# Residuals of two feed-forward stages and a graph layer: added in natural layout on VectorE instead of by identity matmuls on TensorE

**Profile.** The page is one execution under the profiler, slowest core; times in us unless marked ns, Lnnn a source line. Parts: engine busy times, 40 slices in busy tenths (PEclk is TensorE's granted clock), DMA queues, the critical chain, the costliest instruction groups (busy, mean ns, idle before and its releaser), DMA issues. The chain is left out here.

```text
span 1352.5 us, 23502 instructions
## 1 busy us (share of the span) xinstructions
PE 1191.9 (88%) x7244; PEld 600.9 (44%) x7244; DVE 983.0 (73%) x2170; ACT 758.1 (56%) x1129; POOL 696.7 (52%) x464
## 2 busy tenths in 40 slices
PE   5599999999999999999999856999659999999995
PEld 2123233333323332333233314777536677677674
DVE  2588888888988888888888824555247777878762
ACT  2356675666666666656675524555246657557551
POOL 4257666676676676667766335555102233333342
PEclk9999999999999999999999977999879999999998
DMA  4815536534752555265435013222132232222210
GB/s 108 147 40 101 97 89 112 85 93 86 132 86 83 96 103 96 88 109 91 99 76 85 17 35 95 93 79 71 52 114 96 81 94 86 92 93 75 81 47 24
DMA packets 88186, 115.82 MB, mean 86 GB/s; under 512 B 9664, under 2 KB 61248, under 8 KB 88128
## 3 DMA queue, kind: packets, MB, share of 16 engines
q1 hardware_dynamic: 88128, 115.12, 38.0%
HBM read 81.54 MB, written 33.55 MB: 85 GB/s over the span
## 5 line engine op out<-in xcount | busy, mean ns | idle before, releaser
L295 POOL TENSOR_TENSOR masked_f<-probs_f,maskT_f 128x1024 f32<-128x1024 f32 x128 | 309.2, 2420 | 221.9 <-ACT probs_f L389 190.9
L484 DVE TENSOR_REDUCE row_max_f<-nat_ps_f 128x1 f32<-128x512 f32 x512 | 325.5, 681 | 70.5 <-PE nat_ps_f L675 68.8
L389 ACT ACTIVATE probs_f<-st_ps_f 128x1024 f32<-128x1024 f32 x256 | 251.3, 1023 | 91.4 <-PE st_ps_f L688 90.2
L515 DVE TENSOR_TENSOR masked_f<-probs_f,maskT_f 128x1024 f32<-128x1024 f32 x128 | 232.8, 1819 | 5.6 <-issue 3.3
L675 PE MATMUL nat_ps_f<-k_stack_f,q_stack_f 96*128 96x512 bf16 x512 | 174.1, 399 | 56.0 <-DVE row_max_f L484 34.7
L675 PEld LDWEIGHTS nat_ps_f<-k_stack_f,q_stack_f 96*128 96x128 bf16 x512 | 40.1, 98 | 243.6 <-DVE row_max_f L484 171.9
L705 PE MATMUL out_ps_f<-masked_f,v_stat_f 128*32 128x512 f32 x1024 | 142.9, 608 | 2.1 <-POOL masked_f L295 2.0
L705 PE MATMUL out_ps_f<-probs_f,v_stat_f 128*32 128x512 f32 x1024 | 139.6, 618 | 0.5
L688 PE MATMUL st_ps_f<-q_stack_f,k_stack_f 99*128 99x512 bf16 x512 | 134.4, 381 | 0.4
L277 POOL TENSOR_SCALAR adj_is_f<-adj_in_f 128x512 bf16<-128x512 int32 x64 | 124.2, 1942 | 4.9 <-DMA adj_in_f<-in_adj 4.9
L1598 DVE SCALAR_TENSOR_TENSOR g_tm<-g_a_ps,g_col,g_a 128x512 f32<-128x512 f32 x128 | 86.9, 742 | 25.4 <-ACT g_col L1424 17.2
(11 more groups left out here) (140 smaller groups left out, 1940.1 us busy)
## 6 DMA issues: line engine op xcount, KB each, us to landing
adj_in_f<-in_adj SPq DMA_DIRECT2D x16, 1024.0 KB, 5.6
g_neg<-neg SPq DMA_DIRECT2D x32, 512.0 KB, 3.4
part<-qk_part_f SPq DMA_DIRECT2D x16, 768.0 KB, 3.3
q_stack_f<-part SPq DMA_DIRECT2D x96, 128.0 KB, 6.4
k_stack_f<-part SPq DMA_DIRECT2D x96, 128.0 KB, 7.1
neg<-neg_out_f SPq DMA_DIRECT2D x16, 512.0 KB, 10.8
x_in_f<-in_x SPq DMA_DIRECT2D x16, 256.0 KB, 2.9
attn<-attn_sb_f SPq DMA_DIRECT2D x16, 256.0 KB, 2.1
```

The lines of the kernel that those rows point to most:

```text
L295: nc.gpsimd.tensor_tensor(masked[:, u % 2, 2:4, :], probs[:, u % 2, 2:4, :], maskT[p][:, 0, u % CH, :].rearrange("p (a n) -> p a n", a=1). ...
L389: nc.scalar.activation(probs[:, u % 2, 2 * pair:2 * pair + 2, :], st_ps[:, 2 * pair:2 * pair + 2, :], ACT.Exp, scale=SCALE).then_inc(exp_d ...
L484: nc.vector.tensor_reduce(row_max[:, g, k // 2, c:c + 1], nat_ps[:, j, :], AX_X, ALU.max).then_inc(nat_used, 1)
L515: nc.vector.tensor_tensor(masked[:, slot, 2 * pair:2 * pair + 2, :], probs[:, u % 2, 2 * pair:2 * pair + 2, :], maskT[p][:, r, u % CH, :]. ...
```

**Timings so far.**

- median of 3 runs (lowest to highest): 1346.38 us (1343.1 to 1350.6)
- profiled execution: time / span: 1354.29 us / 1352.5 us
- mean granted clock of TensorE: 0.964
- busy: PE / PEld / DVE / ACT / POOL: 1191.9 / 600.9 / 983.0 / 758.1 / 696.7 us
- stretch 845 to 965 us (tail): PE busy, granted clock: 120.00 of 120 us, 1.00
- stretch 1050 to 1310 us (graph encoder): PE / DVE / ACT / POOL busy: 256.35 / 200.46 / 161.54 / 87.36 of 260 us
- identity matmuls: L1144, L1532, L1563: 128 records each, 275 ns each

**Task.**

```python
# layer 0, for x (16, 512, 128) and adj (16, 512, 512)
attn_out = masked_attention(src, adj) @ Wo + bo
x = _ln(src + attn_out, g1, beta1)
ff = gelu(x @ W1 + b1) @ W2 + b2
h = _ln(x + ff, g2, beta2)
# layer 1
residual = h
h = _gat(h, adj, W1, a1)                      # graph attention, twice
h = _gat(h, adj, W2, a2)
h = _ln(residual + h, g_ln1, b_ln1)
ff = relu(h @ w_ff1 + b_ff1) @ w_ff2 + b_ff2
return _ln(h + ff, g_ln2, b_ln2)
# _ln(x, g, b) = (x - mean) * rsqrt(var + 1e-5) * g + b, over the last axis
```

**Patch.** In the tail, GpSimd makes y_res = z1 * g1 + (beta1 + b2) from the natural rows, and VectorE adds it to the feed-forward's product in PSUM and puts y_sum into SBUF; statistics and normalising then read y_sum. The addition of x_bo and attn_in goes from GpSimd to VectorE. z1 and z2 get two buffers each, and z2 is stored to DRAM beside h. In the graph encoder, GpSimd makes h_res = z * g2 + beta2 from the stored z, and y_res from z1; VectorE adds both to PSUM. The identity matmuls and the second output of ScalarE (t_yT_b2, g_yT_b) are gone. The vectors of LayerNorm and b2 are also loaded as rows, broadcast to the 128 partitions.

```diff
@@ encoder_tail
+                sp.dma_start(z_dram[n], z2[p][:]).then_inc(z2_stored[p], 16)
...
+            for rows, vec in ((g1_rows, g1), (beta1_rows, beta1), (b2_rows, b2)):
+                sp.dma_start(rows[:], vec.partition_broadcast(P)).then_inc(rows_in, 16)
@@ gpsimd
-                nc.gpsimd.tensor_tensor(res[:], x_bo[:], attn_in[p][:], ALU.add).then_inc(res_ready, 1)
+            def make_residual(n, p):
+                pool.wait_ge(z1_ready, n + 1)
+                if not (isinstance(n, int) and n < 2):
+                    pool.wait_ge(y_summed, n - 1)
+                nc.gpsimd.tensor_tensor(y_res[p][:], z1[p][:], g1_rows[:]...broadcast_to([P, CH, D]),
+                                        ALU.mult).then_inc(z1_scaled, 1)
+                pool.wait_ge(z1_scaled, n + 1)
+                nc.gpsimd.tensor_tensor(y_res[p][:], y_res[p][:], c_rows[:]...broadcast_to([P, CH, D]),
+                                        ALU.add).then_inc(y_res_ready, 1)
             def step(b, p, m, f1=True, f2=True, b1=True, b2=True, b3=True):
                 if b2:
                     add_inputs(b + 2, p, m + 1)
                     norm1.take_root(pool, b + 2)
                 if f1:
                     norm2.take_root(pool, b - 1)
+                if b1:
+                    make_residual(b + 1, 1 - p)
@@ scalar
-                nc.scalar.activation(yT_b2[p][:], z1_ps[:], ACT.Identity, scale=cols[:, 0:1], bias=beta1_b2[:, 0:1])...
@@ tensor
-                    last = nc.tensor.matmul(y_ps[p][:, c, :], yT_b2[p][:, c * P:(c + 1) * P], ident_f[:], start=False, stop=True)
@@ vector
+                nc.vector.tensor_tensor(res[:], x_bo[:], attn_in[p][:], ALU.add).then_inc(res_ready, 1)
...
-                norm2.take_stats(dve, n, y_ps[p], z2_ready)
+                nc.vector.tensor_tensor(y_sum[:], y_ps[p][:], y_res[p][:], ALU.add).then_inc(y_summed, 1)
+                dve.wait_ge(y_summed, n + 1)
+                norm2.take_stats(dve, n, y_sum, z2_ready)
@@ gat_encoder
-                sp.dma_start(hR[:], h_dram[n]).then_inc(hR_loaded, 16)
+                sp.dma_start(z_in[:], z_dram[n]).then_inc(z_loaded, 16)
@@ gpsimd
             def step(b, f1=True, f2=True, b1=True, b2=True, b3=True):
                 if f1:
                     norm1.take_root(pool, b - 1)
                 scale_wh(b, 1)
+                if f1:
+                    shift_residual(b)          # h_res = z_scaled + b0_rows
+                if b1:
+                    scale_residual(b + 1)      # z_scaled = z_in * g0_rows
+                if f1:
+                    scale_first(b - 1)         # z1_scaled = z1 * g1_rows
                 if f2:
                     norm2.take_root(pool, b - 2)
+                if f1:
+                    shift_first(b - 1)         # y_res = z1_scaled + c_rows
+                if f2:
                     affine(b - 2)
                 if b2:
                     scale_wh(b + 2, 0)
@@ scalar
-                for dst, bias in ((yT, cols[:, 1:2]), (yT_b, b_ln1_ff2[:, 0:1])):
-                    nc.scalar.activation(dst[:], o_flat, ACT.Identity, scale=cols[:, 0:1], bias=bias).then_inc(yT_ready, 1)
+                nc.scalar.activation(yT[:], o_flat, ACT.Identity, scale=cols[:, 0:1], bias=cols[:, 1:2]).then_inc(yT_ready, 1)
@@ tensor
-                    last = nc.tensor.matmul(o_ps[:, i, :], hR[:, i * P:(i + 1) * P], ident_f[:], start=False, stop=True)
...
-                    last = nc.tensor.matmul(y_ps[:, i, :], yT_b[:, i * P:(i + 1) * P], ident_f[:], start=False, stop=True)
@@ vector
-                norm1.take_stats(dve, n, o_ps, z1_ready)
+                nc.vector.tensor_tensor(o_sum[:], o_ps[:], h_res[:], ALU.add).then_inc(o_summed, 1)
+                dve.wait_ge(o_summed, n + 1)
+                norm1.take_stats(dve, n, o_sum, z1_ready)
...
-                norm2.take_stats(dve, n, y_ps, z2_ready)
+                nc.vector.tensor_tensor(y_sum[:], y_ps[:], y_res[:], ALU.add).then_inc(y_summed, 1)
+                dve.wait_ge(y_summed, n + 1)
+                norm2.take_stats(dve, n, y_sum, z2_ready)
```

More of the change, by code:

```diff
@@ L956, in encoder_tail @@
         bo_rows = sb("t_bo", [P, D])
-        cols = sb("t_cols", [P, 5])
+        cols = sb("t_cols", [P, 4])
         b1_col = sb("t_b1", [P, FC])
-        beta1_b2 = sb("t_beta1_b2", [P, 1])
+        g1_rows, beta1_rows, b2_rows = sb("t_g1_rows", [P, D]), sb("t_beta1_rows", [P, D]), sb("t_b2_rows", [P, D])
+        c_rows = sb("t_c_rows", [P, D])
         x_in = [sb(f"t_x{p}", [P, CH, D]) for p in range(2)]
@@ L963, in encoder_tail @@
         res = sb("t_res", [P, CH, D])
-        z1, z2 = sb("t_z1", [P, CH, D]), sb("t_z2", [P, CH, D])
+        z1 = [sb(f"t_z1{p}", [P, CH, D]) for p in range(2)]
+        z2 = [sb(f"t_z2{p}", [P, CH, D]) for p in range(2)]
+        y_res = [sb(f"t_y_res{p}", [P, CH, D]) for p in range(2)]
+        y_sum = sb("t_y_sum", [P, CH, D])
         yT = sb("t_yT", [P, N])
-        yT_b2 = [sb(f"t_yT_b2{p}", [P, N]) for p in range(2)]
         gT = [sb(f"t_gT{p}", [P, FC, N]) for p in range(2)]
@@ L1022, in _ @@
                 sp.sem_inc(h_stored[p], 16)
+                sp.sem_inc(z2_stored[p], 16)
             with nc.allow_non_contiguous_dma(reason="columns of biases"):
-                for k, vec in enumerate((g1, beta1, g2, beta2, b2)):
+                for k, vec in enumerate((g1, beta1, g2, beta2)):
                     sp.dma_start(cols[:, k:k + 1], vec.rearrange("(p a) -> p a", a=1)).then_inc(w_in, 16)
                 sp.dma_start(b1_col[:], b1.rearrange("(f p) -> p f", p=P)).then_inc(w_in, 16)
+            for rows, vec in ((g1_rows, g1), (beta1_rows, beta1), (b2_rows, b2)):
+                sp.dma_start(rows[:], vec.partition_broadcast(P)).then_inc(rows_in, 16)
             feed_forward_loads(sp, w1_sb, w2_sb, W1, W2, w_in)
@@ L1043, in _ @@
                 after(h_stored[p], 16 * (B // 2 + 1))
+                after(z2_stored[p], 16 * (B // 2 + 1))
         @block.gpsimd
@@ L1057, in add_inputs @@
                                         ALU.add).then_inc(x_bo_ready, 1)
-                pool.wait_ge(x_bo_ready, n + 1)
-                if not (isinstance(n, int) and n == 0):
-                    pool.wait_ge(z1_ready, n)
-                nc.gpsimd.tensor_tensor(res[:], x_bo[:], attn_in[p][:], ALU.add).then_inc(res_ready, 1)
+            def make_residual(n, p):
+                pool.wait_ge(z1_ready, n + 1)
+                if not (isinstance(n, int) and n < 2):
+                    pool.wait_ge(y_summed, n - 1)
+                nc.gpsimd.tensor_tensor(y_res[p][:], z1[p][:], g1_rows[:].rearrange("p (a d) -> p a d", a=1).broadcast_to([P, CH, D]),
+                                        ALU.mult).then_inc(z1_scaled, 1)
+                pool.wait_ge(z1_scaled, n + 1)
+                nc.gpsimd.tensor_tensor(y_res[p][:], y_res[p][:], c_rows[:].rearrange("p (a d) -> p a d", a=1).broadcast_to([P, CH, D]),
+                                        ALU.add).then_inc(y_res_ready, 1)
             add_inputs(0, 0, 0)
-            pool.wait_ge(w_in, 16 * 8)
-            nc.gpsimd.tensor_tensor(beta1_b2[:], cols[:, 1:2], cols[:, 4:5], ALU.add).then_inc(bias_ready, 1)
+            add_inputs(1, 1, 0)
             pool.wait_ge(half_ready, 1)
             norm1.take_root(pool, 0)
-            add_inputs(1, 1, 0)
             norm1.take_root(pool, 1)
+            pool.wait_ge(rows_in, 16 * 3)
+            nc.gpsimd.tensor_tensor(c_rows[:], beta1_rows[:], b2_rows[:], ALU.add).then_inc(bias_ready, 1)
+            pool.wait_ge(bias_ready, 1)
+            make_residual(0, 0)
             def step(b, p, m, f1=True, f2=True, b1=True, b2=True, b3=True):
@@ L1081, in _, with take_y @@
         def _(act):
-            act.wait_ge(bias_ready, 1)
-            def take_y(n, p):
+            act.wait_ge(w_in, 16 * 7)
+            def take_y(n):
                 act.wait_ge(z1_turned, n + 1)
@@ L1108, in step @@
                 if b1:
-                    take_y(b + 1, 1 - p)
+                    take_y(b + 1)
                 if f2:
@@ L1121, in turn, with turn_z1, turn_z2 @@
                 last.then_inc(done, 1)
-            def turn_z1(n):
+            def turn_z1(n, p):
                 pe.wait_ge(z1_ready, n + 1)
                 if not (isinstance(n, int) and n == 0):
-                    pe.wait_ge(yT_b2_ready, n)
-                turn(z1, z1_ps, z1_turned)
-            def turn_z2(n):
+                    pe.wait_ge(yT_ready, n)
+                turn(z1[p], z1_ps, z1_turned)
+            def turn_z2(n, p):
                 pe.wait_ge(z2_ready, n + 1)
@@ L1132, in turn_z2 @@
                     pe.wait_ge(h_ready, n)
-                turn(z2, z2_ps, z2_turned)
+                turn(z2[p], z2_ps, z2_turned)
             def ff_second(n, p):
                 pe.wait_ge(gelu_ready, (n + 1) * FC)
-                pe.wait_ge(yT_b2_ready, n + 1)
                 if not (isinstance(n, int) and n < 2):
-                    pe.wait_ge(z2_ready, n - 1)
```

(143 more changed lines are left out.)

42 lines of the change are left out of this document (22 added, 20 removed).

**Predicted.** TensorE was taken to hold the kernel, with a second loop close behind. From 1346, +14 in the tail, -9 in the graph encoder and +2 for loads and z gave 1353, stated as 1354 us; range 1338 to 1366.

**After the run.** The edit cost 5.7% of the run time.

| | before | after |
|---|---|---|
| median of 4 runs (lowest to highest) | 1344.77 us (1343.1 to 1350.6) | 1421.51 us (1421.32 to 1427.75) |
| ratio, 95% interval | | 1.0574 (1.0529 to 1.0618) |
| span of the profiled execution | 1352.5 us | 1419.3 us |
| up to the tail's first transpose | 821.0 | 821.5 |
| from there to the graph encoder's first matmul | 160.0 | 174.5 |

The times in the lower rows are us of the profiled executions, from the first starts of the transposes and of the matmul on the graph encoder's weights (821.0 and 981.0 before, 821.5 and 996.0 after). The traces hold 66.8 us of the 77 between the medians; the profiled execution of before was itself one of the longer ones. Of the 66.8, 52 lie in the graph encoder and 14.5 in the tail.

What follows compares the result with a forecast made beforehand.

Steps and rivals of the forecast that it cites:

- a gain of 9: Graph encoder: 0.4 us gained per batch, 5 us in all, and 4 us in the first and last batches.
- the ring of VectorE and GpSimd: Graph encoder: z2, scaled, out_sb, whs, root, z1, join, statistics of y, join; 20.0 us without the wait for TensorE's scores.
- What bounds the graph encoder: Graph encoder: VectorE and GpSimd in a ring hold the batch at 20.2 to 20.3 us, although TensorE would need only 18.9.
- TensorE's saving: Identity pairs removed: 0.9 us per batch at each of three places, 43 us in all if nothing else bound.
- the forecast 20.2 to 20.3: Graph encoder batch in us after the change, against 20.66 before: 0.4 us gained per batch.
- normalising from SBUF takes 0.3 off twice: Graph encoder: two normalisings per batch each get 0.3 us shorter, from 1.08 for 1.37 us in the tail.
- The adds: VectorE's y_sum adds 0.8 us per batch in the tail and 0.85 in the graph encoder.
- The tail: Encoder tail: GpSimd's loop grows to 10.0 us per batch, 1.3 more; +16 us over 12 full batches, less 2 at the end.
- The strongest way to faster: Graph encoder looser than read: TensorE's 1.8 us per batch returns, 29 us, against 14 lost in the tail: 1333 us.

**Why the prediction was wrong.**

The forecast was 1354 us, slightly slower or no change; measured were 1421.51 against 1344.77, 5.7% slower. The direction was the one held likeliest (0.46), the size far off, and of the 67 us that the traces show, 52 lie in the graph encoder, where a gain of 9 was forecast.

**The main cause.** GpSimd's products hold up two kinds of VectorE instructions that work between SBUF buffers, the normalising (which the change moved from PSUM to SBUF) and the masking of scores, and in the graph encoder both lie on the ring of VectorE and GpSimd that sets the batch. A batch there went from 20.66 to 24.65 us. Of that, normalising z1 took 2.69 for 1.37 us, normalising z2 1.99 for 1.37, and two of the eight score maskings 1.45 and 1.77 for 0.68 each. With the sums put back into PSUM and the load of z issued earlier, so that the same products meet hardly any such instruction, a batch took 21.5 us, the graph encoder 381.0 instead of 423.3 us (371.5 before the change) and the kernel 1379.26 us instead of 1421.51. With the products themselves cut to 4 elements a batch took 20.8 us and the graph encoder 374.5 us.

**What bounds the graph encoder: right.** The prediction read a ring of VectorE and GpSimd (normalising z2, two products, scaling of wh, root, normalising z1, scores, statistics, scores) that alone takes 20.0 us and lets TensorE's saving through only in part. After the change the ring ran as read, and TensorE, relieved of 43 us, waited some 4 us per batch for the scaled wh. With the products left out, 20.8 us follow from the same 20.0. One small misreading: batches before alternated between 20.3 and 20.66 us, so that the forecast 20.2 to 20.3 would have gained 0.25 us per batch and not 0.4.

**The step that failed: "normalising from SBUF takes 0.3 off twice".** The 1.08 us came from the tail, where mostly a root and no product of GpSimd ran beside that instruction. From SBUF it does take less when GpSimd runs no product (1.12 for 1.37 us), but beside its products it took up to 3.65 in the graph encoder. The term was set at -0.6 us per batch and measured +1.9. A hint lay in the trace of before, in the tail: normalising from SBUF had a median of 341 ns but a longest of 1359, while from PSUM none took over 413 (ns, shortest, median and longest, in the last two lines).

```profile
919.16 1.09 DVE L932 TENSOR_SCALAR t_z<-t_res,mean_var_t,inv_t 128x128 f32<-128x128 f32 x4
...
L932 DVE TENSOR_SCALAR t_z<-t_res,mean_var_t,inv_t x64: 314/341/1359, 818.8 to 946.2; 128x128 f32<-128x128 f32 x64
L932 DVE TENSOR_SCALAR t_z<-t_y_ps,mean_var_t,inv_t x64: 400/402/413, 842.4 to 970.1; 128x128 f32<-128x128 f32 x64
```

**The step that was left out.** GpSimd's products were priced as its own time only, and taken as free where it was idle. But z is loaded late: its load stands in the queue behind a load of the mask that waits for the first masking, GpSimd waits 10 us for it, and so two products fall on the second masking: +1.9 us per batch. With the load moved to the front of the step alone, the kernel took 1395.74 us.

**The adds: right in the main.** y_sum was put at 0.8 to 0.85 us and took 0.7.

**The tail: the mechanism right, its sum in part by luck.** Its batch was forecast at 10.0 us and took 9.8, since GpSimd has two more products before it can take the next input. That here this queue and not the held-up instruction sets the time was shown: with the sums in PSUM the normalising fell from 4.01 to 1.37 us and the batch only from 9.8 to 9.7; with the products left out it was 7.9, near the 7.81 of TensorE's 8.71 less 0.9. From the tail's first transpose to the graph encoder's first matmul it is 14.5 us longer, and +14 was forecast, 16 in the full batches less 2 at the end. By the starts of GpSimd's roots the eleven full batches between the 7th root and the 29th brought 11.6 us and the end gave back 3.0; the other 5.9 came ahead of the 7th root, for which nothing had been put. They are the products' doing too: with these left out and all loads kept, that stretch took 27.6 us, against 28.7 before and 34.5 after the change.

**The strongest way to faster.** It was that TensorE's whole saving comes back, 1333 us. It did not, since the ring bound: even with GpSimd's residual products left out the kernel took 1345.59 us, 4 less than the 1349.55 of the kernel before measured beside it.

**TensorE's clock.** Its granted clock from 1080 to 1340 us fell from 0.99 to 0.91. That it lengthened the batch can be ruled out as far as the profile shows waits: in the same stretch neither engine of the ring waited for TensorE or ScalarE. Beside GpSimd's waits for z, 110.9 us in all, VectorE and GpSimd waited only for each other and, for some 3 us, each for a result of its own (us in total, times, longest):

```profile
DVE g_z L932 <- POOL inv_g L926: 37.7, 22, 3.4
...
POOL g_scaled L1415 <- DVE g_z L932: 10.7, 11, 1.0
```

**Open.** Why the masking and the normalising are held up and the statistics, also from SBUF, are not, no run isolated. Nor was the kernel measured with the sums in PSUM and no product beside any masking, so the last 0.7 us of the 21.5 are read from the trace alone.

**What to carry to other kernels.**

Work moved to an idle GpSimd is not free for VectorE: before moving it, list what VectorE runs at that time, and whether those instructions have an operand in PSUM (unharmed here) or work between SBUF buffers (normalising and masking were held up here, statistics were not). The same holds for moving an input of VectorE's from PSUM to SBUF: it then also meets GpSimd's old work. When a product lies off the critical path, its place in time still matters, and a late load or a wait in another engine's queue can decide it. And when TensorE is busy at 98% or more, look for a second ring of nearly the same length before counting its savings: here 20.0 us stood behind 20.66.

**What the runs showed of the hardware.**

Beside GpSimd's 128x512 products, a normalising of 128x128 in fp32 from SBUF took 1208 ns at the median in the tail, and 344 with the residual products left out. From PSUM it took 402 to 404 ns at the median in every run that read it there, with products beside it and without: slower than from SBUF alone, but steady. The masking, with two SBUF inputs of 128x512, went from 0.68 to 1.77 us. The statistics of 128x128 read from SBUF took 276 to 278 ns at the median, and none over 297, though some started inside a product. It also works the other way: beside the maskings a product of GpSimd took 1.75 for 1.27 us, and the root's two small operations 0.52 and 1.35 for 0.19 and 1.02 us. The sums of a PSUM and an SBUF operand written to SBUF were not seen to stretch: 0.65 to 0.69 us, the one of the graph layer's result beside one of GpSimd's products in every full batch.
